# One block of a vision network on one core: early expert steps and the seam in another order, the return jump of two engines moved, and the split of the threshold search between two engines changed

## The chip, the cores and the metric

The kernel runs on one core of a Trainium2 chip. The metric is the device time of one execution, in microseconds (us). Before the change three executions took 3447.9, 3454.2 and 3461.27 us, with a median of 3454.2 us. The core has five engines with an instruction stream each: TensorE (PE in the profile, its weight loads PEld), VectorE (DVE), ScalarE (ACT), GpSimd (POOL) and SyncE (SP, which here only issues DMAs). They meet through semaphores.

## The reference

The input is 16 images of 192 channels by 32x32 pixels. Three residual layers follow each other; only the second and the third bear on the change. Cut to these:

```python
q, k, v, g = jnp.split(x @ W_qkvg + b_qkvg, 4, axis=-1)     # per image 1024 tokens x 192
attn = softmax(q @ k.T * scale)
gw = softmax(g @ W_gp)                                      # 49 groups
gw = einsum('bng,bmg->bnm', gw, gw)                         # 1024 x 1024 per image
mask = keep_top_values(gw, 0.2)                             # the 204 largest of each row
attn = attn * mask; attn = attn / (attn.sum(-1) + 1e-08)
t = t + (attn @ v) @ W_proj + b_proj
# feed-forward part: top 2 of 4 experts for each token
probs = softmax(x @ gate_w + gate_b)                        # masked to the two largest
h = gelu(x @ w1[e] + b1[e])                                 # exact gelu, 192 -> 768
y = h @ w2[e] + b2[e]; out = sum over e of probs[e] * y[e]
```

## The kernel before

The layer ahead of attention is done for all images in a prologue. Then the images go through a software pipeline, in which image i is in attention, image i+1 in its token and gate products, and image i-2 in the experts. One period of the pipeline, as the engines go through it, has four stages.

**The gates** (`tokens_and_gates`): layer norms, the router of the image before, queries, values and gate logits. From the gate logits come `pg` (softmax over 49 groups), its transposes PT (`WT` in the rows, whose space they share), moments, and the gate weights `gw`: eight tiles of 128x1024, each made by TensorE into two PSUM banks and copied by ScalarE (L1175). Into this stage the first six steps of the experts are mixed: the "early" steps (`EARLY = HT = 6`), whose products wait for block 0 of the sorted rows to arrive by DMA.

**The search** (`search`, VectorE): a threshold for each row of `gw` that leaves 204 values over it. Four shared rounds count, in each of the eight tiles, how many values lie over the present threshold. VectorE counts some tiles itself (`count`, L1931, 128x1024) and ScalarE the others with Sign and an accumulator (`count_round`, L1191); in each round both wait for the other: `next_round` reads ScalarE's sums and makes the next threshold (`nthr`, L1905 ahead of round 0). `COUNTS_BEFORE` says ahead of which expert step ScalarE counts which round. A last count of all eight tiles and the eight largest values under the threshold end the search (`kth`); rows that are still open (`bad`) are reported to GpSimd (`unsettled`), and in a few images VectorE then settles them one by one.

**The experts**, beside the search: tokens are sorted by expert into 11 blocks of 256 rows, 3 steps a block, 33 steps. A step is an up product of 10 matmuls of 256 columns on TensorE (L658 to L662), Gelu on ScalarE (L1208, two halves of 128x256), the high half of the result by ScalarE (L1199) and the low half by GpSimd (L1339). After three steps of a block TensorE makes its down product (`down_block`, 38 matmuls of 192 columns: L692, then L697 to L699), which waits for the low half of the third step, and ScalarE copies the rows out (`copy_rows`). GpSimd scatters the rows of another image (L1362, 16 per image) between its low halves.

**The seam and attention**: TensorE makes the scores of tiles 0 and 1 ahead of the last down block (L887's `weights_T` and `scores` follow); VectorE reduces each to its maximum (`mx`, L2026), ScalarE takes exp (`E`, L1252), VectorE masks (L2031), TensorE transposes and multiplies with the values, over eight tiles.

The order on every engine is written by hand: what stands in a function is issued in that order, and only semaphores let one engine run ahead of another. Images 2 to 14 are a hardware loop on every engine, `Fori(2, LAST)` (TensorE at L948, ScalarE at L1286): on these two the body is experts, attention, outputs, tokens and gates of the next image, so the return jump stands between the gates and the experts. TensorE's loop begins with two loads of an expert's index from a table in memory (`expert_index`, L703), which its weight addresses need.

Of the kernel before, what the change touches and what calls it, by code (L numbers as in the profile page):

```python
# [32 lines left out]
HT = HID // 128  # L33
# [23 lines left out]
COUNTS_BEFORE = {6: 0, 8: 1, 11: 2, 14: 3}  # L57
EARLY, SOON = HT, HT // 2
AMID = {1: 5}
# [8 lines left out]
def up_bank(p, early):  # L68
    return 4 + p % 2 if p < early else p % 4
# [44 lines left out]
def build(nc, x_in, consts, cW1, cb1, cW2, cb2, alpha, beta, Wqkvg, bqkvg, Wproj, bproj, Wgp,  # L114
# [9 lines left out]
    with ctx:  # L124
# [108 lines left out]
        bad = sb("bad", [128, TILES])  # L233
        one_tile = sb("one_tile", [128, TILES])
# [293 lines left out]
        def _(pe):  # L528
# [135 lines left out]
            def up_step(f, p, expert, early=0, follows=False, x_blocks=blocks_x):  # L664
# [5 lines left out]
                if 2 <= p < early:  # L670
                    pe.wait_ge(s.h_act, STEPS * f + p - 1)
                elif p >= early + 4 or follows:
                    pe.wait_ge(s.h_act, STEPS * f + p - 3)
# [76 lines left out]
            def tokens_and_gates(i, f, older=None):  # L750
# [35 lines left out]
                for g in range(4):  # L786
# [10 lines left out]
                    last.then_inc(s.vg_done, 1)  # L797
                for half in range(2, 4):
# [26 lines left out]
                last.then_inc(s.forms_done, 1)  # L825
                for n in range(TILES):
                    if n >= 2:
                        pe.wait_ge(s.gw_ready, TILES * i + n - 1)
                    for b in range(2):
# [10 lines left out]
            def experts(f, of, early, free, before_last=None, follows=False, x_blocks=blocks_x, beside=None):  # L840

                index, index_next = expert_index(of, 0), expert_index(of, 1)
# [35 lines left out]
            def attention(i, f, following):  # L878
# [25 lines left out]
                pe.wait_ge(s.bad_ready, i + 1)  # L904
# [29 lines left out]
            def experts_and_scores(i):  # L934
# [5 lines left out]
                experts(i - 2, table_next, EARLY, lambda: gates_done(i), first_scores)  # L940
# [1202 lines left out]
```

## Time and profile before

| | before |
|---|---|
| times of three runs | 3447.9, 3454.2, 3461.27 us |
| the profiled execution's own time | 3455.74 us |
| its span in the trace | 3453.9 us |
| mean granted TensorE clock, share of full speed | 0.877 |
| TensorE busy | 2582.5 us (75%) |
| VectorE busy | 2536.4 us (73%) |
| ScalarE busy | 1818.9 us (53%) |
| GpSimd busy | 1647.4 us (48%) |

The span runs from the first to the last instruction of the profiled execution; 1.8 us of its own time lie around it. Busy shares are means over stages with different limits, so no engine's share alone says what sets the time. Times in the trace are from the start of the span; one period in the middle of it, with image 9 in its search, serves for all that follows.

### The profile page before, as it was taken

What the parts mean: (1) busy time and instruction counts of PE and PEld (TensorE: products, weight loads), DVE (VectorE), ACT (ScalarE), POOL (GpSimd) and SP (SyncE); (2) the same over time, 40 slices, a digit from 0 to 9 for tenths busy, and PEclk for the clock granted to TensorE, in tenths of its full rate; (3) what the DMA queues carried; (4) which work ended last, traced back from release to release, by engine and by line L of the source; (5) the groups of instructions that cost most, each with busy time, mean ns of one, the idle gap of its engine ahead of it and who ended that gap; (6) DMA issues with size and microseconds to landing.
All of it is one profiled execution on the core that took longest, in us unless ns stands there. A gap on an engine that the chain in (4) does not pass through costs nothing.

```text
span 3453.9 us, 69960 instructions
## 1 busy us (share of the span) xinstructions
PE 2582.5 (75%) x21920; PEld 2060.8 (60%) x21920; DVE 2536.4 (73%) x5798; ACT 1818.9 (53%) x3547; POOL 1647.4 (48%) x1570
## 2 busy tenths in 40 slices
PE   1543547778788787878688787878788787878786
PEld 1422335657566665757566576757576665757676
DVE  5558887778788787877878787878778777877513
ACT  5232526456374746556374745646374746556454
POOL 0010304636555473645456473646555563646562
PEclk9666778999899898989899898989899898989998
DMA  9102103232321413232231413232321413222243
GB/s 214 33 20 118 56 1 87 57 69 64 78 69 38 103 42 91 59 77 63 68 74 41 99 46 82 65 75 65 80 67 44 98 40 91 60 67 64 65 102 79
DMA packets 358250, 242.58 MB, mean 70 GB/s; under 512 B 276641, under 2 KB 329665, under 8 KB 356674
## 3 DMA queue, kind: packets, MB, share of 16 engines
q1 hardware_dynamic: 322496, 171.45, 21.1%
q0 software_dynamic: 24576, 58.75, 5.6%
q10 hardware_dynamic: 10754, 7.00, 0.9%
q8 instruction: 232, 3.80, 0.5%
q14 instruction: 192, 1.57, 0.2%
HBM read 70.78 MB, written 103.42 MB: 50 GB/s over the span
## 4 chain that ended last, share of the span: by engine, by line
PE 29%; issue 25%; POOL 17%; DVE 16%; ACT 6%; DVEq 4%; POOLq 1%; ACTq 1%; DMA 1%; SPq 0%
POOL h_lo L1339 10%; POOL xs_dram L1362 6%; DVEq L1493 4%; PE PS L887 2%; PE PS L658 2%; PE PS L899 2%; PE PS L659 2%; PE PS L900 2%; PE PS L901 2%; PE PS L660 2%; PE PS L661 2%; PE PS L662 2%; DVE xn L1703 2%; DVE E L2031 2%; PE PS L698 1%
## 5 line engine op out<-in xcount | busy, mean ns | idle before, releaser
L1339 POOL TENSOR_TENSOR h_lo<-h,h_hi 128x512 f16<-128x512 f32 x495 | 630.9, 1284 | 436.4 <-ACT h_hi L1199 429.0
L1208 ACT ACTIVATE h<-PS,b_block 128x256 f32<-128x256 f32 x990 | 419.1, 483 | 288.4 <-PE PS L662 276.1
L697 PE MATMUL PS<-W2hl,h_hi 128*128 x2112 | 563.5, 267 | 0.0
L698 PE MATMUL PS<-W2hl,h_hi 128*128 x2112 | 562.4, 266 | 0.0
L699 PE MATMUL PS<-W2hl,h_lo 128*128 x2112 | 559.9, 265 | 0.0
L1931 DVE TENSOR_SCALAR_CACHE_REDUCE scr<-gw,PS 128x1024 f16<-128x1024 f32 x384 | 492.2, 1282 | 72.6 <-issue 37.3
L1260 ACT CAST WT<-PS 128x512 f16<-128x512 f32 x256 | 137.8, 588 | 445.5 <-PE PS L887 445.4
L899 PE MATMUL PS<-V,WT 128*128 128x192 f16 x1024 | 262.9, 257 | 88.7 <-issue 81.0
L1191 ACT ACTIVATE scr<-gw,nthr 128x1024 f16<-128x1024 f32 x256 | 295.0, 1152 | 63.2 <-DVE nthr L1905 39.0
L658 PE MATMUL PS<-X,W1hi 128*128 128x256 f16 x1056 | 289.6, 274 | 34.9 <-ACT h L1208 21.0
L1199 ACT CAST h_hi<-h 128x512 f16<-128x512 f32 x528 | 315.3, 640 | 0.0
L660 PE MATMUL PS<-X,W1hi 128*128 128x256 f16 x1056 | 289.4, 274 | 0.0
L659 PE MATMUL PS<-X,W1lo 128*128 128x256 f16 x1056 | 289.3, 274 | 0.0
L661 PE MATMUL PS<-X,W1st 128*128 128x256 f16 x1056 | 289.3, 274 | 0.0
L662 PE MATMUL PS<-X,W1st 128*128 128x256 f16 x1056 | 289.3, 274 | 0.0
L1362 POOL DMA_INDIRECT xs_dram<-rows,table x256 | 253.4, 990 | 55.3 <-issue 55.0
L2031 DVE SCALAR_TENSOR_TENSOR E<-gw,kth,E 128x1024 f32<-128x1024 f32 x128 | 200.7, 1568 | 98.7 <-ACT E L1252 85.2
L900 PE MATMUL PS<-V,WT 128*128 128x192 f16 x1024 | 263.2, 257 | 0.0
L901 PE MATMUL PS<-V,WT 128*128 128x192 f16 x1024 | 263.2, 257 | 0.0
L692 PE MATMUL PS<-cst 128*128 x352 | 94.2, 268 | 208.2 <-POOL h_lo L1339 147.1
L658 PE MATMUL PS<-X,Q 128*128 128x512 f16 x256 | 103.4, 404 | 185.8 <-ACT E L1252 182.4
L698 PEld LDWEIGHTS PS<-W2hl,h_hi 128*128 128x128 f16 x2112 | 223.4, 106 | 14.4 <-issue 0.4
(418 smaller groups left out, 7195.6 us busy)
## 6 DMA issues: line engine op xcount, KB each, us to landing
ys_dram<-y_rows SPq DMA_DIRECT2D x176, 192.0 KB, 2.0
res_dram<-t SPq DMA_DIRECT2D x15, 768.0 KB, 6.9
y<-res_dram SPq DMA_DIRECT2D x14, 768.0 KB, 9.0
x_main<-x SPq DMA_DIRECT2D x16, 512.0 KB, 3.8
out<-o_main SPq DMA_DIRECT2D x15, 512.0 KB, 2.9
gw<-x SPq DMA_DIRECT2D x8, 768.0 KB, 6.9
xs_dram<-rows SPq DMA_DIRECT2D x5, 1024.0 KB, 8.9
rem<-x SPq DMA_DIRECT2D x16, 256.0 KB, 4.2
```

The costliest lines, as they stand in the source:

```text
L658: mm(o, lh, rh, start=True, stop=False)
L659: mm(o, ll, rh, start=False, stop=False)
L660: mm(o, lh, rl, start=False, stop=False)
L661: mm(o, lr, rr, start=False, stop=False)
L662: return mm(o, both_rests, rr2, start=False, stop=True)
L697: mm(o, h_hi[:, b % 2, j // 2, tok], w_hi, start=False, stop=False)
L698: mm(o, h_hi[:, b % 2, j // 2, tok], w_lo, start=False, stop=False)
L699: last = mm(o, h_lo[:, b % 2, j // 2, tok], w_hi, start=False, stop=j == HT - 1)
L1208: last = a(h32[:, p % 4, m], PS[:, up_bank(p, early), m], ACT.Gelu, bias=biases[:, b, j:j + 1], scale=1.0 / (S_X * S_W))
L1339: g.tensor_tensor(h_lo[:, b % 2, c, :], h32[:, p % 4, :], h_hi[:, b % 2, c, :], ALU.subtract).then_inc(s.h_lo_done, 1)
L1362: g.indirect_dma_start(xs_dram, bass.IndirectOffsetOnAxis(table[:, TILES * k + n:TILES * k + n + 1], 0), rows[:, n, :], None).then_inc(s.s ...
L1931: settled(v.tensor_scalar(junk[0], gw[:, n, :], thr[:, n:n + 1], None, ALU.is_ge, ALU.add, accum_out=cnt[:, n:n + 1]))
```

## The change

Six things are changed.

- Counts: ScalarE counts 3, 3, 4 and 4 tiles in the four shared rounds, where it counted 4 in each; VectorE counts the other 5, 5, 4 and 4. ScalarE's rounds 1, 2 and 3 stand ahead of expert steps 10, 14 and 16, where they stood ahead of steps 8, 11 and 14.
- Early steps: their PSUM banks, and their places among the gate products on TensorE, ScalarE and GpSimd. Step 5 comes behind gate tile 2 instead of tile 1; the ranks of the router come ahead of the gate tiles instead of behind tile 3. The two expert indices are loaded in the middle of the gates.
- Router: VectorE's router weights are split in two, and both parts stand ahead of the PT transposes' low halves instead of behind them.
- Search: VectorE's wait for the last gate tile moves from the end of the gates to the head of the search; the result is the same order of counts.
- Seam: the scores of tiles 0 and 1 stand ahead of down block 9 instead of 10; ScalarE's exp of tile 0 stands ahead of the copies of blocks 9 and 10; `bad` is made on VectorE instead of GpSimd, and `unsettled` comes behind all low halves.
- Loops: on TensorE and ScalarE the loop's body begins with attention, so that the return jump stands between the experts and the rest of attention. VectorE's and GpSimd's loops stay.

TensorE, the place between the gates and the experts, before (L833 is the last gate product, L948 the return jump, L703 an index load, L692 the first down product):

```order
L833 MATMUL PS<-WT 128x512
L948 REGISTER_ALU
L948 COMPARE_AND_BRANCH
L703 TENSOR_LOAD table_next
L703 ISA x2
L703 TENSOR_LOAD table_next
L703 ISA x2
L692 ISA
L692 MATMUL PS<-cst 128x192
```

TensorE, the seam, after (L699 to L701 end the last down block, L956 is the return jump, L660 to L664 are scores):

```order
L700 MATMUL PS<-W2hl,h_hi 128x192
L701 MATMUL PS<-W2hl,h_lo 128x192
L956 REGISTER_ALU
L956 COMPARE_AND_BRANCH
L660 MATMUL PS<-X,Q 128x512
L661 MATMUL PS<-X,Q 128x512
```

The jump has moved from ahead of the first down block to behind the last one, ahead of the scores of tile 2; the index loads are no longer behind it.

VectorE in the gates, before (L1849 are low halves of queries, L1878 and L1879 low halves of PT, L1741 the first router operation):

```order
L1871 TENSOR_TENSOR pg<-gl,sg 128x8x49 x2
L1849 SCALAR_TENSOR_TENSOR Q<-PS,q_bias,Q 64x512 x2
L1878 TENSOR_TENSOR WT<-PS,WT 128x512
L1879 COPY WT<-WT 64x512
L1878 TENSOR_TENSOR WT<-PS,WT 128x512
L1879 COPY WT<-WT 64x512
L1741 TENSOR_REDUCE gs<-ge 128x8
```

The same place after (L1863 are low halves of queries, L1766 to L1777 the router weights, L1896 and L1897 PT):

```order
L1887 TENSOR_TENSOR pg<-gl,sg 128x8x49 x2
L1863 SCALAR_TENSOR_TENSOR Q<-PS,q_bias,Q 64x512 x2
L1766 TENSOR_TENSOR scr<-scr,cst 128x128 x2
L1768 TENSOR_TENSOR scr<-scr 128x128
L1769 TENSOR_REDUCE mg<-scr 128x32
L1771 TENSOR_SCALAR sel<-mg 128x32
L1772 TENSOR_TENSOR mg<-sel,ge 128x32
L1773 TENSOR_REDUCE gs<-mg 128x8
L1774 TENSOR_SCALAR gs<-gs 128x8
L1775 RECIPROCAL gs<-gs 128x8
L1776 TENSOR_SCALAR gs<-gs 128x8
L1777 TENSOR_TENSOR mg<-mg,gs 128x32
L1896 TENSOR_TENSOR WT<-PS,WT 128x512
L1897 COPY WT<-WT 64x512
```

The second part of the router stands between the last query halves and PT; its first part has moved further up, ahead of the first query halves.

ScalarE at the seam, before (L1199 ends the last expert step, L1220 copies blocks 9 and 10, L1252 is exp):

```order
L1199 CAST h_hi<-h 128x512 x2
L1217 REGISTER_ALU
L1219 ISA
L1220 COPY y_rows<-PS 128x384
L1217 REGISTER_ALU
L1219 ISA
L1220 COPY y_rows<-PS 128x384
L1262 ISA
L1248 ISA
L1252 ACT_TABLE_LOAD
L1252 ACTIVATE E,esum<-PS,negm 128x1024
```

And after (L1261 is exp, L1227 the copies, L1298 the return jump):

```order
L1206 CAST h_hi<-h 128x512 x2
L1240 REGISTER_ALU
L1261 ACT_TABLE_LOAD
L1261 ACTIVATE E,esum<-PS,negm 128x1024
L1224 REGISTER_ALU
L1226 ISA
L1227 COPY y_rows<-PS 128x384
L1224 REGISTER_ALU
L1226 ISA
L1227 COPY y_rows<-PS 128x384
L1298 REGISTER_ALU
L1298 COMPARE_AND_BRANCH
```

The first exp has gone ahead of both copies, and the jump stands between the second copy and the second exp. The core of the diff:

```diff
-COUNTS_BEFORE = {6: 0, 8: 1, 11: 2, 14: 3}
-EARLY, SOON = HT, HT // 2
-AMID = {1: 5}
+COUNTS_BEFORE = {6: 0, 10: 1, 14: 2, 16: 3}
+ROUND_TILES = (3, 3, 4, 4)
+EARLY = HT
+EARLY_BANKS = (4, 5, 3, 4, 5, 4)
...
-                if soon:
-                    of_first, of_second = expert_index(table_next, 0), expert_index(table_next, 1)
...
+                if soon:
+                    of_early = (expert_index(table_next, 0), expert_index(table_next, 1))
                 for half in range(2, 4):
                     pe.wait_ge(s.q_hi, 4 * i + half - 1)
                     pe.wait_ge(s.q_lo, 4 * i + half - 1)
                     queries(half)
                 if soon:
-                    for p in range(SOON):
-                        up_step(f - 1, p, of_first, EARLY)
+                    up_step(f - 1, 0, of_early[0], EARLY)
+                    up_step(f - 1, 1, of_early[0], EARLY)
+                    pe.wait_ge(s.vg_evac, 4 * (i + 1))
+                    up_step(f - 1, 2, of_early[0], EARLY)
...
                 if soon:
-                    for p in range(SOON, EARLY - len(AMID)):
-                        up_step(f - 1, p, of_second, EARLY)
+                    up_step(f - 1, 3, of_early[1], EARLY)
...
                 last.then_inc(s.forms_done, 1)
+                if f is not None:
+                    ranks(f, RANK_BANK)
+                if soon:
+                    up_step(f - 1, 4, of_early[1], EARLY)
...
-                    if soon and n in AMID:
-                        up_step(f - 1, AMID[n], of_second, EARLY)
-                    if f is not None and n == 3:
-                        ranks(f, RANK_BANK)
+                    if soon and n == 2:
+                        up_step(f - 1, 5, of_early[1], EARLY)
...
-                    if b == BLOCKS - 1 and before_last is not None:
-                        before_last()
+                    if b == BLOCKS - 2 and before is not None:
+                        before()
...
-            tokens_and_gates(2, 1)
+            of_early = tokens_and_gates(2, 1)
+            experts_and_scores(2, of_early)
             with pe.Fori(2, LAST) as i:
-                experts_and_scores(i)
                 attention(i, i - 2, True)
                 outputs(i - 2, range(0, 2))
-                tokens_and_gates(i + 1, i, i - 2)
-            experts_and_scores(LAST)
+                of_early = tokens_and_gates(i + 1, i, i - 2)
+                experts_and_scores(i + 1, of_early)
...
-                for m in range(ACT_TILES):
+                for m in range(ROUND_TILES[r]):
...
+                if search_image is not None:
+                    act.wait_ge(s.v_lo_done, 4 * (search_image + 1))
+                    exps(search_image, 0)
                 copy_rows(f, BLOCKS - 2, follows)
                 copy_rows(f, BLOCKS - 1, follows)
...
-                    if search_image is not None and p == STEPS - HT // 2 - 1:
-                        unsettled(search_image)
+                if search_image is not None:
+                    unsettled(search_image)
...
-                    for n in range(TILES - ACT_TILES):
+                    for n in range(TILES - ROUND_TILES[r]):
                         count(n)
...
-                v.tensor_reduce(kth[:, :], hot[:, :, :], AX.X, ALU.add).then_inc(s.bad_ready, 1)
+                v.tensor_reduce(kth[:, :], hot[:, :, :], AX.X, ALU.add)
```

## Rows read from the trace of the kernel before

**Rows 1.** Page, part 4: the chain that ended last, by engine and line.

```profile
PE 29%; issue 25%; POOL 17%; DVE 16%; ACT 6%; DVEq 4%; POOLq 1%; ACTq 1%; DMA 1%; SPq 0%
POOL h_lo L1339 10%; POOL xs_dram L1362 6%; DVEq L1493 4%; PE PS L887 2%; PE PS L658 2%; PE PS L899 2%; PE PS L659 2%; PE PS L900 2%; PE PS L901 2%; PE PS L660 2%; PE PS L661 2%; PE PS L662 2%; DVE xn L1703 2%; DVE E L2031 2%; PE PS L698 1%
```

**Rows 2.** One line's instructions: count, shortest/median/longest in ns, first to last start.

```profile
L1905 DVE TENSOR_SCALAR nthr<-PS x16: 160/161/163, 230.2 to 3103.3; 128x4 f32<-128x4 f32 x16
```

**Rows 3.** TensorE and ScalarE jumps: timeline (start, length, [idle before]) and line view.

```profile
1947.46 0.34 PE L692 MATMUL PS<-cst 128*128 x1 [4.80 <-issue]
...
3103.31 0.34 PE L692 MATMUL PS<-cst 128*128 x1 [3.50 <-DVE gates L1807]
...
L948 PEldq COMPARE_BRANCH  x13: 83/3482/3801, 774.3 to 3098.9; - x13
...
L1286 ACTq COMPARE_BRANCH  x13: 40/45/59, 775.4 to 3099.9; - x13
```

**Rows 4.** TensorE in the experts: waits (total, times, longest), timeline, windows (engines, clock).

```profile
PE PS L692 <- POOL h_lo L1339: 7.6, 3, 4.1
...
2019.05 0.27 PE L662 MATMUL PS<-X,W1st 128*128 128x256 f16 x1
...
1947.40:1953.30 5.90, 5.84 (x40) 5.51 (x41) 3.78 (x5) 3.94 (x8) 3.29 (x4) 0.56 0.28 94
1967.00:1971.60 4.60, 4.56 (x40) 4.34 (x41) 3.57 (x11) 4.50 (x10) 3.10 (x3) 0.71 0.44 114
1985.20:1990.40 5.20, 5.19 (x40) 4.64 (x41) 4.82 (x9) 0.83 (x2) 4.80 (x5) 0.67 0.39 100
1990.40:2019.30 28.90, 28.90 (x304) 27.09 (x303) 27.58 (x23) 19.01 (x46) 20.96 (x15) 1.00 0.17 48
```

**Rows 5.** Timeline of the seam, VectorE and TensorE.

```profile
2024.66 1.23 DVE L2026 TENSOR_REDUCE mx<-PS 128x1 f32<-128x1024 f32 x1 [3.37 <-PE PS L662]
2034.37 1.28 DVE L2031 SCALAR_TENSOR_TENSOR E<-gw,kth,E 128x1024 f32<-128x1024 f32 x1 [6.66 <-ACT E L1252]
...
2027.72 0.25 PE L692 MATMUL PS<-cst 128*128 x1 [0.94 <-POOL h_lo L1339]
2034.39 0.51 PE L658 MATMUL PS<-X,Q 128*128 128x512 f16 x1 [3.17 <-ACT E L1252]
```

**Rows 6.** Timeline of the gates and the head of the search.

```profile
1911.29 0.59 PE L658 MATMUL PS<-X,Ahi 128*128 128x512 f16 x1 [2.99 <-issue]
1922.46 0.28 PE L658 MATMUL PS<-X,W1hi 128*128 128x256 f16 x1 [0.71 <-DMA X<-xs_dram]
...
1930.17 0.69 DVE L1878 TENSOR_TENSOR WT<-PS,WT 128x512 f16<-128x512 f32 x1 [4.02 <-ACT WT L1164]
1932.34 0.18 DVE L1741 TENSOR_REDUCE gs<-ge 128x8 f32<-128x32 f32 x1
1938.41 0.19 DVE L1763 TENSOR_TENSOR mg<-mg,gs 128x32 f32<-128x32 f32 x1
...
1941.78 1.93 ACT L1175 COPY gw<-PS 128x1024 f32<-128x1024 f32 x2 [0.21 <-PE PS L833]
1946.38 1.15 ACT L1191 ACTIVATE scr<-gw,nthr 128x1024 f16<-128x1024 f32 x1 [2.67 <-DVE nthr L1905]
1949.32 1.28 DVE L1931 TENSOR_SCALAR_CACHE_REDUCE scr<-gw,PS 128x1024 f16<-128x1024 f32 x1 [2.98 <-issue]
```

**Rows 7.** Page, part 5: groups of instructions (count, busy us, mean ns, idle before).

```profile
L1339 POOL TENSOR_TENSOR h_lo<-h,h_hi 128x512 f16<-128x512 f32 x495 | 630.9, 1284 | 436.4 <-ACT h_hi L1199 429.0
L1208 ACT ACTIVATE h<-PS,b_block 128x256 f32<-128x256 f32 x990 | 419.1, 483 | 288.4 <-PE PS L662 276.1
L1931 DVE TENSOR_SCALAR_CACHE_REDUCE scr<-gw,PS 128x1024 f16<-128x1024 f32 x384 | 492.2, 1282 | 72.6 <-issue 37.3
L1191 ACT ACTIVATE scr<-gw,nthr 128x1024 f16<-128x1024 f32 x256 | 295.0, 1152 | 63.2 <-DVE nthr L1905 39.0
L1362 POOL DMA_INDIRECT xs_dram<-rows,table x256 | 253.4, 990 | 55.3 <-issue 55.0
```

More of the change, by code:

```diff
@@ L68, in up_bank @@
 def up_bank(p, early):
-    return 4 + p % 2 if p < early else p % 4
+    return EARLY_BANKS[p] if p < early else p % 4
 C_ID, C_UP, C_GRP, C_HM, C_P4, C_LT, C_UT, C_IOTA = 0, 128, 640, 736, 740, 744, 760, 776
@@ L669, in up_step @@
                     pe.wait_ge(x_block_loaded[b % 4], 16 * (in_slot(b, 4) * f + b // 4 + 1))
-                if 2 <= p < early:
-                    pe.wait_ge(s.h_act, STEPS * f + p - 1)
+                if 3 <= p < early:
+                    pe.wait_ge(s.h_act, STEPS * f + (p - 2 if p < 5 else 4))
                 elif p >= early + 4 or follows:
@@ L834, in tokens_and_gates, with experts @@
                     last.then_inc(s.gw_done, 1)
-                    if soon and n in AMID:
-                        up_step(f - 1, AMID[n], of_second, EARLY)
-                    if f is not None and n == 3:
-                        ranks(f, RANK_BANK)
-            def experts(f, of, early, free, before_last=None, follows=False, x_blocks=blocks_x, beside=None):
-                index, index_next = expert_index(of, 0), expert_index(of, 1)
+                    if soon and n == 2:
+                        up_step(f - 1, 5, of_early[1], EARLY)
+                return of_early
+            def experts(f, of, early, free, before=None, follows=False, x_blocks=blocks_x, beside=None, of_early=None):
+                index, index_next = of_early or (expert_index(of, 0), expert_index(of, 1))
                 if free is not None:
@@ L1157, in tokens_and_gates @@
                     act.wait_ge(s.b1_ready, f)
-                    for p in range(SOON):
-                        expert_step(f - 1, p, EARLY)
+                    expert_step(f - 1, 0, EARLY)
+                    expert_step(f - 1, 1, EARLY)
                 for b in range(2):
@@ L1167, in tokens_and_gates @@
                 if soon:
-                    for p in range(SOON, EARLY - len(AMID)):
+                    for p in range(2, 5):
                         expert_step(f - 1, p, EARLY)
@@ L1407, in tokens_and_gates @@
                                     ALU.subtract).then_inc(s.v_lo_done, 1)
-                if f is not None and not (isinstance(f, int) and f == 0):
-                    for p in range(EARLY - 1):
+                soon = f is not None and not (isinstance(f, int) and f == 0)
+                if soon:
+                    for p in range(HT // 2):
                         low_hidden(f - 1, p)
@@ L1412, in tokens_and_gates @@
                 g.tensor_tensor(gsd[:, :], gmv[:, :, 1], root_exp[:, :], ALU.pow).then_inc(s.gate_sd, 1)
+                if soon:
+                    for p in range(HT // 2, EARLY):
+                        low_hidden(f - 1, p)
             def experts(f, early, scattered_image, search_image, moves_from=0, biases_at=None):
                 moves = PICKS * TILES if scattered_image is not None else 0
-                for p in range(max(early - 1, 0), early):
-                    low_hidden(f, p)
                 if moves and not moves_from:
@@ L1874, in tokens_and_gates @@
                     low_queries(half)
+                if f is not None:
+                    router_weights(f)
                 for b in range(2):
```

78 lines of the change are left out of this document (43 added, 35 removed).

## Prediction, made before the changed kernel ran

> **What bounds the kernel now.** I read the chain of waits first [rows 1]. No engine holds more than a third of it: TensorE has 29%, GpSimd 17%, VectorE 16%, and 25% is "issue", time in which an engine waited for nothing that the profile shows. Among its lines the low halves of the expert steps (GpSimd, L1339) lead with 10%. So the time is a sequence of handovers, and the change has to be priced period by period. The start of each search gives the period [rows 2]: 16 of them from 230.2 to 3103.3, 191.5 us apart on average. Fourteen images (2 to 15) have early expert steps and the experts beside the search; two run in the prologue without.
>
> Next I read TensorE's timeline at the start of the experts [rows 3]. The last gate copy ends at 1943.71 (1941.78 plus 1.93, [rows 6]), but the first down product starts at 1947.46 after 4.80 us of "issue". The return jump itself has a median of 3482 ns, and in image 15, where it falls through (83 ns), the product starts at 3103.31 and waited for VectorE, not for issue. Then I read the experts by waits and windows [rows 4]: TensorE waits three times for a low half, 7.6 us in all with 4.1 the longest, and three down products run at a low granted clock (0.56, 0.71 and 0.67 of full speed, between the two levels of 1.2 and 2.4 GHz, each after an idle stretch). Where nothing is waited for, 4.5 blocks take 28.9 us at a clock of 1.00: 6.42 a block, of which the down product's 38 matmuls of 192 columns against 30 of 256 have 3.2. The slow ones take 5.9, 4.6 and 5.2 us, that is 2.7, 1.4 and 2.0 too much. TensorE's last up product ends at 2019.3 (E from here on), and beside it VectorE has its threshold at 2021.3 (2024.66 less 3.37) and then waits, 3.37 us for scores and 6.66 us for exp [rows 5]. TensorE with its suppliers ends the search stage, VectorE does not.
>
> **The change part by part**, per period.
>
> *Start of the experts.* With the jump and the index loads gone from behind the gates, the first down product needs only the last gate copy: 1943.71 plus 0.15 for the semaphore, against 1947.46: 3.6 us earlier. Its first pass then follows the gate products without the long idle stretch; I take it at full clock, 2.7 us less. Bounds: all of 2.7, or nothing if the clock has already fallen during the gate products, which wait for ScalarE's copies [rows 6]. I take the full gain, since the other two slow passes also stand behind long waits and nothing else in the stretch is slow. Sum: -6.3.
>
> *Stalls in the experts.* A round of ScalarE's counts delays the next Gelu, thus the next low half, thus TensorE. One count takes 1.15 us and some 0.1 between two [rows 7]: a round of four is 5.0, one of three 3.8. Before, the three rounds inside the experts cost TensorE 7.6 us of waiting and 3.4 of slow passes, 11.0. After, I step the chain from the first down product (time 0): down products at 0.1, 6.6 and 13.1, each up block behind. ScalarE counts round 0 until 3.8, finishes step 9 at 12.2 and counts round 1 until 16.2; steps 10 and 11 are done at 19.3. GpSimd's low half with a scatter costs 1.28 + 0.99 and gaps, 2.3 [rows 7], so step 11 has its low half at 23.4, and TensorE, done with step 14's predecessors at 19.6, waits about 3.5. Round 2 (21.5 to 26.6) gives a wait of 1.5, of which 1.0 is the slow pass before it, and round 3 (29.5 to 34.6) one of 3.7. That is 7.7 less what overlaps, with the slow passes again near 11. I put the difference at 0. Bounds: -11.0, if every round falls where TensorE has a lead, and +7.3, if all three cost what the worst costs now (4.1 and 2.0, 18.3 in all).
>
> *Seam.* Before, the scores of tile 2 start at 2034.39, E + 15.1, after 3.17 us for the exp of tile 0 [rows 5]. After, what stands between E and them is the last Gelu (two of 0.48, [rows 7]), the scores of two tiles (tile 1's ran from 2024.66 to 2026.78, 2027.72 less 0.94 [rows 5], so 4.3), two down products of 3.2 and the jump of 3.5: 15.2. The exp is no longer late: it ends by E + 10 (under VectorE, below). So the jump moves into a place that has just been emptied for it, and the gain is 0. Bounds: -3.0 if the jump costs next to nothing there (its shortest record is 83 ns), +0.8 if it costs its longest and the copies of the last blocks add to it. ScalarE's own jump is 45 ns [rows 3], but its second exp now stands behind the copy of block 10, at E + 12.5; the mask of tile 1 has the two matmul groups of tile 0 to hide in. I take 0.
>
> *Gates.* Early step 0 waits for block 0's DMA in both orders (1922.46, [rows 6]), and the gate copies of ScalarE end the stage behind it. VectorE's router work (1932.34 to 1938.6, 6.3 us) moves into its idle stretches, one of them the 4.02 us ahead of PT [rows 6]; if the second half of it does not fit, PT's low half is late by at most its 2 to 3 us, and the gate products behind it. The index loads stand behind the value products, where TensorE was idle for 2.99 ahead of the first queries [rows 6]; they lie beside the wait for queries. I put the stage at 0, between -2 and +6.3.
>
> *VectorE.* One count is 1.28 and 0.19 of idle, 1.47 [rows 7]; two more cost 2.9. The first one stood behind the wait for the last gate copy and then 2.98 of "issue", which is this engine's return jump (1949.32, [rows 6]); with the wait at the head of the search the jump lies beside the copies, and counting starts near 1943.9: 5.4 earlier. The threshold comes 2.5 earlier, at 2018.8, and E by 6.3, at 2013.0. So the maximum of scores 0 (1.23 [rows 5]) no longer waits for TensorE but for the threshold, and the exp behind it ends near 2022, E + 9 to E + 10: 5 us ahead of its use by the scores of tile 2. Off the path, then, and the extra counts cost nothing until they are 5 us later. Nothing moves on SP; GpSimd's `unsettled` goes behind the last low half, and nothing on TensorE waits for it now. In the two images of the prologue no experts hide the two counts: +2.9 each, +6.
>
> **Sum.** Fourteen periods at -6.3 are -88, the prologue +6: -82. The profiled execution took 3455.7 us (1.8 outside its span of 3453.9), 0.04% over the median of 3454.2. That gives 3373 us. Adding up the ends of the terms at the likeliest one's own odds, a period is worth -9.5 to -2: 3329 to 3434.
>
> A rule of the Trainium skill can be set beside the term of the jump. The rows show 83 ns for the one that falls through and 3482 for those that return [rows 3]. The skill's page "Advanced Engine Details and Errata", section "Control Flow Timing", has a compare-and-branch at about 108 ns; by that the jump would cost 0.1 at the seam. The returning rows speak against it, the one that falls through agrees.
>
> **Rivals.**
>
> *(a) No gain.* The 6.3 us are given back in the gates: the index loads, now in the middle of the stage, hold TensorE's queue ahead of queries 2 and 3 (about 3 us were idle at the like place before, [rows 6]), and the router ahead of PT on VectorE makes the gate products late. For it: the stage is a chain from the DMA to the last copy, and anything longer than its slack shifts all of it. Against it: VectorE had 4.02 us of idle just there. At +6.3 a period the time is 3456 + 6, 3462. That the change does not do what it says (the jump's cost comes back in full at the seam and the clock of the first pass stays low: -3.6 + 3.5) ends at the same place.
>
> *(b) Slower: ScalarE's late rounds starve TensorE.* Rounds 2 and 3 have only two expert steps between them, where three lay between rounds before. Round 3 must have its threshold when ScalarE is there: by the stepping above VectorE delivers it near 29.4 and ScalarE is ready at 29.5. If VectorE, with five counts in the first two rounds, comes later, ScalarE stands and all of the steps behind it. For it: low halves already lead the chain [rows 1]. Against it: VectorE starts 5.4 earlier. Price: three stalls of a whole round (5.1) and a slow pass each (2.0), 21.3 against 11.0, +10.3 - 6.3 = +4.0 a period: 3456 + 56 + 6 = 3518. It decides from 17.3 us of stalls a period (11.0 + 6.3).
>
> *(c) The jump is short at the seam*, as in its 83 ns record [rows 3]: another -3.0 a period, of which 14 make 42: 3331. Against it: 12 of 13 records are long.
>
> **How the numbers follow.** The forecast has 0.62, (a) 0.18, (b) 0.13, (c) 0.07. Half a per cent, 17 us, is about what a measurement of this kernel can tell from no change, so faster means under 3437. Nearly all of the forecast's band lies under it (0.61), with (c) and a little of (a), where part of the gain is given back (0.04): 0.72. The rest of (a) is 0.14, and (b) with 0.01 of the forecast 0.14 slower. The range of 8 in 10 takes in the forecast, (c) and most of (a): 3322 to 3460.
>
> **What would show it.** TensorE's idle ahead of the first down product falls from 4.80 to about 1, and its clock in that pass rises from 0.56; 3 to 4 us of "issue" stand ahead of the scores of tile 2 instead; VectorE's wait of 3.37 ahead of `mx` goes and that of 6.66 ahead of the mask gets shorter; the three waits for low halves sum to 7 to 8; the last gate copy stands as far behind the DMA of block 0 as before; search starts are some 6 us closer. It is wrong if the waits for low halves pass 17 us, if idle time appears ahead of the late queries or the gate products, or if the clock of the first pass stays low.

## The result: 3395 us, and the profile after

The changed kernel took 3395.1 us (median of 4 runs, 3389.9 to 3405.0), the kernel before 3451.1 beside it: a ratio of 0.984, 95% interval 0.981 to 0.987, or 56 us less. The forecast was 3373, that is 82 less; the range of 3322 to 3460 holds the time. The profiled execution after took 3405.0 us with a span of 3403.1.

The chain of waits of the kernel after, part 4 of its page, and the starts of its searches (the view of one line, as in [rows 2]):

```profile
issue 30%; POOL 26%; PE 24%; DVE 7%; POOLq 5%; ACT 3%; DMA 2%; DVEq 2%; ACTq 1%; SPq 0%
...
L1922 DVE TENSOR_SCALAR nthr<-PS x16: 160/160/161, 231.4 to 3054.8; 128x3 f32<-128x3 f32 x16
```

"Issue" has grown from 25% to 30% of the chain [rows 1] though the kernel is faster. That growth is not the jump: without one on TensorE it is still 29% (`straight`, below). The searches are 188.2 us apart on average, 191.5 before: 3.3 closer, where the forecast had some 6.

Where the time went is read stage by stage. I cut each period at seven instructions of the trace: the end of the last gate copy, the first down product, the last up product (E), the first transposes of tile 0 in attention, attention's last product with the values, the router's last matmul, early step 0, and the next last gate copy. These are means over the same eleven periods of both traces (images 3 to 14 without 7, in which, as in image 2, rows are settled one by one):

| stage (us) | before | after | change | forecast |
|---|---|---|---|---|
| last gate copy to first down product | 3.47 | 0.15 | -3.32 | -3.6 |
| first down product to last up product (E) | 71.98 | 70.50 | -1.48 | -2.7 |
| E to tile 0's transposes (the seam) | 19.05 | 17.54 | -1.51 | 0 |
| attention, to the last product with the values | 48.57 | 49.17 | +0.60 | not priced |
| to the router's end | 14.13 | 14.21 | +0.08 | 0 |
| router's end to early step 0 | 13.85 | 14.59 | +0.74 | 0 |
| early step 0 to last gate copy | 21.65 | 22.62 | +0.97 | 0 |
| period | 192.70 | 188.78 | -3.92 | -6.3 |

Over the whole span, which is 50.8 us shorter (3453.9 and 3403.1): 7.9 are lost up to the last gate copy of image 2, 50.8 gained in the thirteen periods from there to that of image 15, and 7.9 behind it.

The table's first line, in the timelines (start, length, engine, line, in brackets the idle time before and what ended it):

```profile
1924.97 0.26 PE L694 MATMUL PS<-cst 128*128 x1 [1.20 <-ACT gw L1182]
...
1923.80 1.01 ACT L1182 COPY gw<-PS 128x1024 f32<-128x1024 f32 x1 [0.21 <-PE PS L842]
...
1924.85 1.28 DVE L1947 TENSOR_SCALAR_CACHE_REDUCE scr<-gw,PS 128x1024 f16<-128x1024 f32 x1 [3.03 <-ACT gw L1182]
```

The first down product now starts 0.15 us behind the last gate copy (1924.81), released by it; [rows 3] had 4.80 of "issue" there. VectorE's first count starts with it, where [rows 6] had it 5.6 behind.

The experts, as in [rows 4]: TensorE's waits, then windows over the first down product and those behind the first and the last wait (columns: us, then busy time and count of PE, PEld, DVE, ACT, POOL, then granted clock, DMA share, GB/s):

```profile
PE PS L694 <- POOL h_lo L1350: 8.2, 3, 3.7
...
1924.90:1928.50 3.60, 3.53 (x41) 3.19 (x42) 3.41 (x5) 3.54 (x6) 1.51 (x2) 1.00 0.27 94
1948.20:1951.80 3.60, 3.52 (x40) 3.18 (x41) 0.51 (x5) 3.54 (x8) 3.13 (x3) 1.00 0.11 40
1966.80:1971.90 5.10, 5.06 (x41) 4.72 (x42) 4.75 (x7) 0.00 (x0) 4.33 (x4) 0.67 0.08 27
```

Again three waits, 8.2 us against 7.6; the first pass runs at a clock of 1.00 instead of 0.56, and of the later ones the last is slow (0.67).

The seam (E is at 1994.39), the jump, and early step 0 in the next gates:

```profile
2008.94 0.39 PE L660 MATMUL PS<-X,Q 128*128 128x512 f16 x1 [2.69 <-issue]
2011.10 0.27 PE L895 MATMUL PS<-cst,E 128*128 128x128 f32 x1
...
L956 PEldq COMPARE_BRANCH  x13: 83/3876/4221, 861.2 to 3137.6; - x13
...
2000.25 1.21 DVE L2046 TENSOR_REDUCE mx<-PS 128x1 f32<-128x1024 f32 x1
2006.88 1.28 DVE L2051 SCALAR_TENSOR_TENSOR E<-gw,kth,E 128x1024 f32<-128x1024 f32 x1 [3.72 <-issue]
...
2087.00 0.39 PE L660 MATMUL PS<-X,W1hi 128*128 128x256 f16 x1 [3.84 <-DMA X<-xs_dram]
```

These lines are one period's; the seam of this period gained more than the mean (18.92 us before, 16.72 after). The scores of tile 2 wait 2.69 us for the jump and no longer for exp of tile 0 [rows 5]; `mx` has no wait before it. In the next gates TensorE stands 3.84 us ahead of early step 0 for block 0's transfer, where [rows 6] had 0.71.

### The profile page after: what moved, and what is told of

It reads as the page before. It is cut to its first block, busy times and chain, and to the rows that moved or that the text cites. A ratio compares the mean times of both kernels' runs of the same rounds, so it can differ in the third digit from the quotient of the medians.

```text
span 3403.1 us, 69902 instructions
## 1 busy us (share of the span) xinstructions
PE 2575.4 (76%) x21920; PEld 2034.9 (60%) x21920; DVE 2557.9 (75%) x5878; ACT 1776.9 (52%) x3483; POOL 1627.5 (48%) x1554
## 4 chain that ended last, share of the span: by engine, by line
issue 30%; POOL 26%; PE 24%; DVE 7%; POOLq 5%; ACT 3%; DMA 2%; DVEq 2%; ACTq 1%; SPq 0%
POOL h_lo L1350 8%; POOL xs_dram L1373 5%; PE PS L700 3%; PE PS L699 3%; PE PS L701 3%; POOL h L1392 3%; POOL rows L1392 3%; POOLq L1401 2%; PE PS L660 2%; PE PS L661 2%; PE PS L662 2%; PE PS L664 2%; PE PS L663 2%; POOLq L1399 2%; POOL rstd L1345 2%
## 5 line engine op out<-in xcount | busy, mean ns | idle before, releaser
L1350 POOL TENSOR_TENSOR h_lo<-h,h_hi 128x512 f16<-128x512 f32 x495 | 623.4, 1271 | 537.4 <-ACT h_hi L1206 529.3
L1947 DVE TENSOR_SCALAR_CACHE_REDUCE scr<-gw,PS 128x1024 f16<-128x1024 f32 x416 | 533.2, 1282 | 89.8 <-ACT gw L1182 57.5
L700 PE MATMUL PS<-W2hl,h_hi 128*128 x2112 | 540.5, 256 | 0.0
L699 PE MATMUL PS<-W2hl,h_hi 128*128 x2112 | 540.1, 256 | 0.1
L701 PE MATMUL PS<-W2hl,h_lo 128*128 x2112 | 538.8, 255 | 0.0
L660 PE MATMUL PS<-X,W1hi 128*128 128x256 f16 x1056 | 296.5, 281 | 62.5 <-DMA X<-xs_dram 60.0
L662 PE MATMUL PS<-X,W1hi 128*128 128x256 f16 x1056 | 296.6, 281 | 0.0
L663 PE MATMUL PS<-X,W1st 128*128 128x256 f16 x1056 | 296.1, 280 | 0.0
L664 PE MATMUL PS<-X,W1st 128*128 128x256 f16 x1056 | 295.2, 280 | 0.0
L1198 ACT ACTIVATE scr<-gw,nthr 128x1024 f16<-128x1024 f32 x224 | 258.5, 1154 | 33.4 <-DVE nthr L1958 28.2
L2051 DVE SCALAR_TENSOR_TENSOR E<-gw,kth,E 128x1024 f32<-128x1024 f32 x128 | 208.4, 1628 | 56.2 <-issue 56.2
L660 PE MATMUL PS<-X,Q 128*128 128x512 f16 x256 | 106.0, 414 | 187.1 <-ACT E L1261 138.7
L1261 ACT ACTIVATE E<-PS,negm 128x1024 f32<-128x1024 f32 x128 | 143.8, 1124 | 164.3 <-DVE negm L2047 164.1
L700 PEld LDWEIGHTS PS<-W2hl,h_hi 128*128 128x128 f16 x2112 | 213.7, 101 | 16.9 <-issue 1.8
```

Source lines behind the costliest of these rows:

```text
L660: mm(o, lh, rh, start=True, stop=False)
L662: mm(o, lh, rl, start=False, stop=False)
L663: mm(o, lr, rr, start=False, stop=False)
L664: return mm(o, both_rests, rr2, start=False, stop=True)
L699: mm(o, h_hi[:, b % 2, j // 2, tok], w_hi, start=False, stop=False)
L700: mm(o, h_hi[:, b % 2, j // 2, tok], w_lo, start=False, stop=False)
```

## The experiments

Most kernels are the new one with one part taken back or altered; times are medians, with the ratio to the kernel before, run beside it on the same chip (3451 to 3456 us).

**The loops put back** (`jump_back`), and **the gates, the counts, the seam put back**, one at a time. The loops, TensorE's here and ScalarE's in the same way:

```diff
             with pe.Fori(2, LAST) as i:
+                experts_and_scores(i, None)
                 attention(i, i - 2, True)
                 outputs(i - 2, range(0, 2))
-                of_early = tokens_and_gates(i + 1, i, i - 2)
-                experts_and_scores(i + 1, of_early)
+                tokens_and_gates(i + 1, i, i - 2)
```

> The new kernel with the loops of TensorE and ScalarE put back: the return jump again between the gates and the experts (the expert indices are loaded there once more for the down products), the rest as in the new kernel. Theory A (the jump costs about as much at the seam as it did behind the gates, but behind the gates it also let TensorE's clock fall): the first down product starts 4.5 to 5 us behind the last gate copy instead of 1.2, its pass takes 5.8 instead of 3.5, the seam gets 3.7 shorter (tile 0's transposes at E + 13.9 as in the last image of the new kernel, where the jump falls through); net +2 to +3 a period, 13 times: 3421 to 3435 us against the new kernel's 3395. Rival B (a jump is a jump, its place is worth nothing): 3395 within 10. Rival C (the jump was hidden behind the gates anyway): faster, near 3350.

Measured: 3448 us, 0.999 (0.998 to 1.000). The whole gain is gone, some 20 us more than theory A gave. By stage it is close to A: TensorE is idle for 4.8 us ahead of the first down product (it starts 3.72 behind the last gate copy), its pass takes 5.6, and E to tile 0's transposes 13.87. From that product to E it takes 72.8 us instead of 70.5, and attention, which A left out, 50.5 instead of 49.2.

```diff
-                if f is not None:
-                    router_compare(f)
                 for half in range(2):
                     low_queries(half)
...
-                if f is not None:
-                    router_weights(f)
                 for b in range(2):
                     dve.wait_ge(s.pt_hi, 2 * i + b + 1)
...
+                if f is not None:
+                    router_compare(f)
+                    router_weights(f)
```

(and with it the old places of the early steps, the ranks and the index loads.)

> The new kernel with the gates stage in the old order on all engines (early steps 0 to 2, 3 and 4, 5 behind gate tile 1; index loads ahead of the queries; ranks behind tile 3; router behind PT on VectorE); seam, loops and counts new. Theory A (the new order of the gates loses: it runs into block 0's transfer, 37.2 us from the router's end to the last gate copy against 35.5 before): 1.7 us less a period, 3371 us. Rival B (the stage ends on the transfer in either order): 3395 within 8. Rival C (the new order of the gates is what keeps TensorE's clock up for the first down product): the first pass takes 5 us or more again, 3410 to 3430.

Measured: 3479 us, 1.008 (1.007 to 1.010): slower than before. The stage itself did get shorter, as A says (router's end to last gate copy 35.8 us, after 37.2), but the search stage lost 5.7. The timelines of TensorE and VectorE there, with the last gate copy at 1959.70:

```profile
1962.14 0.34 PE L694 MATMUL PS<-cst 128*128 x1 [3.49 <-DVE gates L1816]
...
1962.18 0.16 DVE L1916 TENSOR_SCALAR nthr<-PS 128x3 f32<-128x3 f32 x1
1965.48 1.28 DVE L1941 TENSOR_SCALAR_CACHE_REDUCE scr<-gw,PS 128x1024 f16<-128x1024 f32 x1 [3.15 <-issue]
```

With no jump in front of it the first down product waits for the router's `gates` on VectorE, 2.44 behind the copy, and the thresholds and counts are late too. That is the row of image 15 in [rows 3], "3.50 <-DVE gates L1807", in every period. A named the wrong sign; C came nearest (the first pass took 4.6 to 5.1, 4.9 on average), but the row shows another reason than the one it gave: a wait for the router.

```diff
-COUNTS_BEFORE = {6: 0, 10: 1, 14: 2, 16: 3}
-ROUND_TILES = (3, 3, 4, 4)
+COUNTS_BEFORE = {6: 0, 8: 1, 11: 2, 14: 3}
+ROUND_TILES = (4, 4, 4, 4)
```

> The new kernel with ScalarE counting 4 tiles in each of the four rounds, ahead of steps 6, 8, 11 and 14, as before. Theory A (the search's counts neither gained nor lost: TensorE's waits for low halves sum to 8.0 us a period before and 8.2 after, and VectorE's threshold is off the path): within 10 us of the new kernel's 3395, the prologue's images 5 us shorter. Rival B (the gain of the experts' stage comes from the counts): waits for low halves and slow passes grow by 2 us or more a period, 3420 or more. Rival C (the two more counts on VectorE delay the threshold and with it exp of tile 0): 3370 or less.

Measured: 3377 us, 0.980 (0.977 to 0.983), 18 less than the new kernel and between A and C. By the medians the new counts cost something, but the six times run from 3359 to 3399 us and the interval touches the new kernel's (0.981 to 0.987). In the profiled execution, the fastest of the six, the two prologue periods take 333.5 us together (after 342.4, before 335.5), the experts 69.8 instead of 70.5, attention 47.8.

```diff
-                    if b == BLOCKS - 2 and before is not None:
+                    if b == BLOCKS - 1 and before is not None:
...
+                copy_rows(f, BLOCKS - 2, follows)
+                copy_rows(f, BLOCKS - 1, follows)
                 if search_image is not None:
                     act.wait_ge(s.v_lo_done, 4 * (search_image + 1))
                     exps(search_image, 0)
-                copy_rows(f, BLOCKS - 2, follows)
-                copy_rows(f, BLOCKS - 1, follows)
```

> The new kernel with the old order at the seam: scores of tiles 0 and 1 ahead of the last down block, exp of tile 0 behind the copies of blocks 9 and 10, GpSimd's report three low halves earlier; gates, loops and counts new. Theory A (the new order of the seam takes 5.2 us out of it, into which the jump of 3.7 was moved): with the old order the jump hides behind the wait for exp of tile 0, the transposes of tile 0 come at E + 19 instead of E + 17.5, +1.5 a period: 3416 us. Rival B (jump and wait add up): E + 22, +4.5 a period, 3458. Rival C (the seam's order is worth nothing): 3395 within 8.

Measured: 3451 us, 1.001 (1.000 to 1.003), between A and B. From E to tile 0's transposes it took 20.7 us, +3.2, where A gives 1.5 and B 4.5. Its profiled execution was its fastest (3430), with attention at 47.2 in nearly every image; what the others did there was not profiled.

**The rotation alone** (`rotation_only`): the loops of the new kernel with gates, seam and counts of the old one, which is the three edits above together.

> The kernel before with nothing but the loops of TensorE and ScalarE rotated (and the expert indices kept from the gates, and the search's wait moved): gates, seam and counts in the old order. Theory A (neither the jump nor the router alone held the first down product: with the jump gone it waits for the router's table on VectorE, 2.45 behind the last gate copy instead of 3.47, and at the seam the jump is added in part to the wait for exp of tile 0): -1 and +1.7 a period, 3455 to 3465, no faster than before. Rival B (the step as the prediction priced it: the first product follows the last copy at once): -6.3 at the start, +1.7 to +3.7 at the seam: 3395 to 3415.

Measured: 3465 us, 1.003 (1.001 to 1.004). Theory A holds: 2.42 us to the first down product, its pass still 4.8 to 6.2 (5.1 on average), hardly a gain at the seam (18.9). So three parts hang together: undo the rotation, the gates or the seam and 53, 84 or 56 us are lost; alone the rotation loses 9. The gates alone and the seam alone were not run.

**No jump on TensorE** (`straight`):

```diff
-            with pe.Fori(2, LAST) as i:
+            for i in range(2, LAST):
```

> The new kernel with TensorE's loop over images 2 to 14 written out, so that TensorE has no return jump at all; ScalarE, VectorE and GpSimd keep theirs. Theory A (the jump at the seam costs what the last image saves, where it falls through: transposes of tile 0 at E + 13.9 instead of E + 17.5): -3.7 a period, 13 times, 3395 - 48 = 3347 us, 15 more or less for attention's two lengths (47.2 or 50). Rival B (ScalarE's second exp, behind its own jump, is what is waited for): at most 1 us a period, 3385 or more. Rival C (code that is never run twice has to be fetched all along): slower than 3395.

Measured: 3377 us, 0.976 (0.973 to 0.978), 18 less than the new kernel where A gave 48. The seam did what A says: from E to tile 0's transposes 13.86 us, 3.68 less. Of that 2.7 is the start of the scores of tile 2 and 1.0 their length: 2.2 us at a granted clock of 1.00 in every period, where the new kernel has 3.5 to 3.9 at 0.56 to 0.60 in seven of the eleven. But attention takes 50.65 in its mean of periods, +1.5, so a good part was given back behind the seam. Its chain:

```profile
issue 29%; POOL 26%; PE 24%; DVE 8%; POOLq 5%; ACT 3%; DMA 2%; DVEq 2%; ACTq 1%; SPq 0%
```

**Block 0 earlier** (`block0`):

```diff
+                make_rows(newest, range(0, 3))
...
-                sp.wait_ge(s.rows_made, 16 * 4 * (newest + 1))
+                sp.wait_ge(s.rows_first, 16 * (newest + 1))
...
+                load_block(f, 0)
+                make_rows(newest, range(3, 4))
+                sp.wait_ge(s.rows_made, 16 * 3 * (newest + 1))
-                for b in range(4):
+                for b in range(1, 4):
                     load_block(f, b)
```

> The new kernel with block 0 of the sorted rows loaded as soon as the part of X2 that it overwrites has been read, ahead of the last of the four row transposes, instead of behind all four; a semaphore of its own for the first transpose. Theory A (the gates stage of the new kernel ends on block 0's arrival: 14.6 us behind the router, then 22.6 to the last gate copy): block 0 lands 3 to 4 us earlier, TensorE waits no more ahead of early step 0, which runs at full clock; the router's end to the last gate copy 34 to 35 us instead of 37.2, -2 to -3 a period, 3355 to 3370. Rival B (ScalarE's copies end the stage whatever block 0 does): 3395 within 8.

Measured: 3402 us, 0.983 (0.980 to 0.986), the same as the new kernel. Step 0 started 11.3 us behind the router instead of 14.6, and router's end to last gate copy took 35.6 instead of 37.2. So the transfer was what held the new gates, by at least 1.6 us. TensorE's waits for it between 1000 and 3000 us, in the order before, new, `block0` (us in total, times, longest):

```profile
PE PS L658 <- DMA X<-xs_dram: 4.1, 6, 1.2
...
PE PS L660 <- DMA X<-xs_dram: 42.4, 10, 5.4
...
PE PS L665 <- DMA X<-xs_dram: 9.2, 10, 1.6
```

What ends the stage at 35.6, close to the old order's 35.5, was not tested. The 1.6 us were lost again later (experts +0.8, seam +0.5, attention +0.5); why was not followed. The profiled execution was one of its two longest (3413).

**GpSimd's sums left out** (`sums_out`):

```diff
-                    g.tensor_tensor(dst, dst, weight, ALU.mult)
-                    pool.drain()
-                    last = g.tensor_tensor(y[:, :, :], y[:, :, :], dst, ALU.add)
+                    last = g.tensor_tensor(dst[:, 0, 0:TILES], dst[:, 0, 0:TILES], one_tile[:, :], ALU.mult)
                     pool.drain()
```

> The new kernel with GpSimd's two multiplications and two additions that sum an image's expert rows left out (its gathers stay), so the expert part is missing from the images that go through them. Theory A (attention's two lengths, 47.2 and 50 us, come from VectorE being held while GpSimd does these four operations of 12.4 us together; the prologue's images, which have none, take 41.4 to 43): attention takes 42 to 44 us in every image, -6 a period, about 3310. Rival B (TensorE's clock or the exps set the two lengths): attention stays at 47 or more, 3380 to 3400.

Measured: 3291 us, 0.952 (0.949 to 0.955). This kernel leaves the expert part out of the images that go through these sums. Attention takes 40.3 us on average, 8.9 less, and 40.2 to 43.4 over all periods. What it removes is seen in the timeline of the new kernel, GpSimd and VectorE at once:

```profile
2035.68 3.43 POOL L1400 TENSOR_TENSOR y<-y,rows 128x1536 f32<-128x1536 f32 x1 [1.47 <-issue]
2039.26 2.75 POOL L1398 TENSOR_TENSOR h<-h,gates_next 128x1536 f32<-128x1536 f32 x1
2042.15 3.42 POOL L1400 TENSOR_TENSOR y<-y,h 128x1536 f32<-128x1536 f32 x1
...
2036.61 2.52 DVE L2066 SCALAR_TENSOR_TENSOR den<-esum,msum 128x2 f32<-128x2 f32 x1
2039.20 0.17 DVE L2067 RECIPROCAL rden<-den 128x2 f32<-128x2 f32 x1
2039.45 2.58 DVE L2068 TENSOR_SCALAR rden<-rden 128x2 f32<-128x2 f32 x1
...
2042.84 1.27 DVE L2059 TENSOR_TENSOR WT<-PS,WT 128x512 f16<-128x512 f32 x2
...
2044.21 0.32 PE L907 MATMUL PS<-V,WT 128*128 128x192 f16 x1 [6.58 <-issue]
```

And the same two operations of VectorE in the kernel without the sums:

```profile
1972.55 0.15 DVE L2064 SCALAR_TENSOR_TENSOR den<-esum,msum 128x2 f32<-128x2 f32 x1
1973.01 0.17 DVE L2066 TENSOR_SCALAR rden<-rden 128x2 f32<-128x2 f32 x1
```

Two operations on 128x2 elements last 2.52 and 2.58 us, until GpSimd's operation of 1536 columns ends (2039.11 and 2042.01), and 0.15 and 0.17 us without it. TensorE's product with the values needs the low halves that VectorE makes behind them (`WT`, done at 2044.11), and so it stands for 6.58 us, which the trace puts down to "issue". A rule of the Trainium skill fits, on the page "Advanced Engine Details and Errata", section "VectorE Performance Modes": VectorE's second port to SBUF is shared with GpSimd, and two-port VectorE instructions and GpSimd's block each other. The trace agrees with the blocking; which port it is, and whether these two operations use two, no run here shows.

**The counts taken apart** (`old_tiles`, `old_places`): the lines of `old_counts`, one at a time.

> The new kernel with ScalarE counting 4 tiles in each round as before, but its rounds at their new places, ahead of steps 6, 10, 14 and 16. With the old places as well the kernel took 3377 us. Theory A (the split of the tiles costs: 3 us for each image of the prologue, and a VectorE that ends its rounds later): most of that gain is here, 3380 to 3387. Rival B (the places cost, round 3 two steps behind round 2): 3390 to 3400 here, since the longer first rounds stay close to the later ones.

> The new kernel with ScalarE's rounds at their old places (ahead of steps 6, 8, 11 and 14) and the new split of 3, 3, 4 and 4 tiles: the fourth of the four combinations (new split and new places 3395, old split at new places 3440, old split and old places 3377). Theory A (the new places cost two long stalls, which the shorter rounds only ease; the split by itself costs the prologue's two images 9 us and hardly more): 3378 to 3390. Rival B (shorter rounds help wherever they stand, 45 us as at the new places): 3330 to 3350. Rival C (at the old places ScalarE now waits for VectorE's five counts and starves TensorE): 3400 or more.

Measured: 3440 us, 0.996 (0.995 to 0.998), and 3434 us, 0.995 (0.993 to 0.996). The first agrees with neither of its theories; the second is its rival C. Over the same stretch of each trace (1000 to 3000 us), what one engine waits for the other's count or threshold, in the order new, old counts, `old_places`, `old_tiles` (us in total, times, longest):

```profile
ACT scr L1198 <- DVE nthr L1958: 0.8, 3, 0.3
DVE PS L1954 <- ACT scr L1198: 37.3, 24, 3.1
...
ACT scr L1198 <- DVE nthr L1958: 3.4, 10, 0.4
DVE PS L1954 <- ACT scr L1198: 22.5, 20, 2.1
...
ACT scr L1198 <- DVE nthr L1958: 40.5, 31, 2.0
...
DVE PS L1954 <- ACT scr L1198: 88.2, 31, 4.4
```

At the early places with three tiles for ScalarE, it waits 40.5 us for thresholds from a VectorE that counts five; at the late places with four tiles, VectorE waits 88.2 for ScalarE. TensorE's waits for low halves over the same stretch are 86.3 us (new), 81.9 (old counts), 96.6 and 100.6 (`old_places`, `old_tiles`), and the experts take 71.8 and 72.5 us instead of 70.5. Split and places belong together; of the two matched pairs the old one is 18 us faster in the new kernel by the medians.

**Faster versions.** `old_counts_straight` joins two of the edits above; `scaled_by_scalar` also moves GpSimd's multiplications to ScalarE:

```diff
+                    if f is not None and n in SCALE_AFTER:
+                        k, m0 = SCALE_AFTER[n]
+                        dst = (y_first, y_second)[k]
...
+                        for m in range(m0, m0 + TILES // 2):
+                            last = a(dst[:, m, :], dst[:, m, :], ACT.Copy, scale=gates_next[:, TILES * k + m:TILES * k + m + 1])
```

> The new kernel with the old counts (4 tiles a round, ahead of steps 6, 8, 11 and 14) and with TensorE's loop written out. Each alone took 18 us off. Theory A (they act at different places, the counts in the search and the prologue, the jump at the seam): the sum, 3355 to 3365. Rival B (both act through attention's two lengths, of which each can only be had once; without the jump attention was 50.6 in every image): 3370 or more.

Measured: 3362 us, 0.973 (0.971 to 0.975), on A's side, though attention takes 50.5 us on average, as B has it.

> As the kernel with the old counts and TensorE's loop written out, and ScalarE multiplies the gathered expert rows with their gates (16 pieces of 128x192 behind its tiles 3 to 6 of attention), which were GpSimd's two multiplications; GpSimd only adds. Theory A (VectorE is held in attention while GpSimd goes through whole images: 8.6 us a period went with all four operations gone): about half of that, 3 to 5 us a period, 3300 to 3320. Rival B (ScalarE's exps come late behind the extra pieces, TensorE waits for them instead): no gain, 3350 or more.

Measured: 3339 us, 0.966 (0.965 to 0.968), the fastest version that computes all. Attention fell by 2.3 us (50.5 to 48.2), less than A's 3 to 5, and the time is outside A's range as well. The two additions still hold VectorE, each one an operation on 128x2 elements:

```profile
1988.52 3.43 POOL L1407 TENSOR_TENSOR y<-y,rows 128x1536 f32<-128x1536 f32 x1 [1.91 <-ACT rows L1287]
2002.40 3.75 POOL L1407 TENSOR_TENSOR y<-y,h 128x1536 f32<-128x1536 f32 x1 [10.46 <-ACT h L1287]
...
1989.28 2.68 DVE L2073 SCALAR_TENSOR_TENSOR den<-esum,msum 128x2 f32<-128x2 f32 x1
2002.90 3.27 DVE L2073 SCALAR_TENSOR_TENSOR den<-esum,msum 128x2 f32<-128x2 f32 x1
```

## Why the prediction was right, and where its steps missed

*Start of the experts, -6.3: the sum was nearly right and the cause was not.* Measured -3.32, and 2.45 for the first pass on average (5.98 to 3.53 us; at a clock of 1.00 a pass takes 3.5, where the step had worked out 3.2). But the step said that with jump and index loads gone the product "needs only the last gate copy". It needed the router's table too, and `rotation_only` shows 2.42 us of it left. What made room was the router's move on VectorE, which the prediction priced in the gates at 0: with it put back (`old_gates`) the same wait is there. The row for it stood in [rows 3]: in image 15, without the jump, the product already waited for VectorE. I read there that it was not "issue", and did not ask what the 3.50 was.

*Stalls, 0.* Stepping the chain gave waits of 3.5, 1.5 and 3.7; measured 3.32, 1.20 and 3.71 in the period shown. The waits as such did not change. The stage gained 1.48 where the first pass alone gave 2.45, so this term was +1.0, within its bounds.

*Seam, 0: mis-sized, -1.5.* The step took the start of the scores of tile 2 from one period, E + 15.1 before, and forecast 15.2. Over the eleven periods it was E + 16.1 before (15.0 to 17.7) and is E + 14.4 now: before was mis-sized by 1.0, and the jump shows with 2.5 us on average (2.69 in the row above) and not 3.5. The length of these scores is a term that the step left out. They take 2.2 us at a granted clock of 1.00 and up to 3.9 at 0.56, behind waits of 2.3 to 3.2 us. They were slow in five of the eleven periods before and are slow in seven now, 2.9 and 3.1 us on average, so they gave back 0.2; in the period shown they went the other way, from 3.9 to 2.2. Rival (c), the short jump, is refuted by the row of L956: 3876 ns in the median, 83 only where it falls through. `straight` gives its price at that place, 3.68 us.

*Gates, 0: mis-sized, +1.7, the larger part of the shortfall.* The step had block 0's DMA as the common bound, and counted the 2.99 us of index loads as lying beside a wait. In fact the gates before did not end on block 0: the last gate copy came 35.3 to 35.7 us behind the router, whether step 0 started 13.3 or 15.0 behind it. In the new order it does, 22 to 24 us behind step 0: TensorE's waits for the transfer grew from 4.1 to 42.4 us between 1000 and 3000 us (3.84 in the row above), and `block0` gives 1.6 us of the stage back.

*Attention, not priced, +0.6 on average.* It takes 47.2 to 48.1 or about 50 us, in both kernels, and `sums_out` shows that it is GpSimd's sums that make it longer than 40. Which one an image gets goes with where the sums fall. In the kernel before GpSimd's first multiplication starts 20.9 us behind tile 0's transposes in each of the six images with 47.3 or 47.4 us, and 18.8 in each of the five with 50.0 or 50.1. In the new kernel 18.8 goes with 49.8 to 50.2, 20.3 with 47.2 and 21.6 with 47.9 to 48.1; in `straight` 23.8 to 24.1 goes with 50.5 to 51.0. No run set the place by itself, but a shift upstream moves it. In `jump_back` and `straight` it took 1.3 and 1.5 us back. I had not looked at this stage.

*VectorE and the prologue.* The threshold comes 1.7 us earlier behind the last gate copy than before (76.3 instead of 78.0; forecast 2.5) and is off the path. The last gate copy of image 2 comes 7.9 us later, 6.9 of them in the prologue's two periods; the forecast was 6.

*Rivals.* (a), the gain given back in the gates, happened for 1.7 of its 6.3 us. (b) did not: TensorE's waits stayed at 8. Its mechanism is there all the same, as `old_places` shows when the places are not moved with the split.

In sum the forecast was 82 us and the measured gain 56: the time came out in the range, with terms that missed on both sides. That the seam's gain made up for a part of the others is luck. Per period 6.3 against 3.9: experts short by 1.5, gates by 1.7 and attention by 0.7, seam better by 1.5.

## What to carry to other kernels

A wait that hides another wait shows only one of them: before pricing the removal of a jump, look at the period in which it falls through and ask who releases the next instruction there. Parts of a change that clear one path, here the rotated loop, the new order of the gates with the router's move, and the order at the seam, can be worth nothing apart: the rotation taken out lost 53 us, and put in alone it lost 9, so test a part both ways. A period read as typical may be one of two kinds, as at this seam; take the mean over periods before pricing. And where two engines share a round of work, move the split and the places together.

## What the runs showed of the hardware

TensorE's return jump takes 3.5 us (before) and 3.9 us (after) in the median where it is taken, ScalarE's 45 ns in its own record (VectorE's is followed by 3.0 to 3.2 us of idle time). VectorE's operations on 128x2 elements last up to 3.27 us while GpSimd goes through 1536 columns, and 0.15 to 0.17 without. TensorE's first down product takes 3.5 us at a granted clock of 1.00 where 1.2 us of idle time stand ahead of it, 4.9 on average behind 3.5 us (`old_gates`) and 6.0 behind 4.5. The jump and the held operations stand in the trace as "issue" or as a plain duration and not as a wait for an engine. Taken out, TensorE's jump was worth 18 us and GpSimd's sums, which are work as well, 104.
